# A transformer layer on eight cores: rope one block later with three buffers, held-back down weights, and a projection begun beside the last blocks

## What was changed

In the first plan a group is roped two blocks after it ended in place of one (`lag`), with three buffers in place of two for `raw` and `xsw`. The first two groups of the projection are issued beside the last two blocks (one group in the second plan); the projection goes through six PSUM banks in place of four. The transfers of the weights of down from the eighth piece on wait until all four parts of hT are read back (first plan alone).

```diff
+        self.lag = 2 if self.ahead else 1
+        self.nraw = self.lag + 1
...
-        self.raw = [A.alloc(kw // 2, BF16) for _ in range(2)]
-        self.xsw = [A.alloc(kw // 2, BF16) for _ in range(2)]
+        self.raw = [A.alloc(kw // 2, BF16) for _ in range(P.nraw)]
+        self.xsw = [A.alloc(kw // 2, BF16) for _ in range(P.nraw)]
...
+        def project(k):
+            f, t = k // P.nt, k % P.nt
+            if t == 0:
+                wait_piece(e, P, NA + NFP + f)
+            if k >= 6:
+                e.wait_ge(S["a_se"], k - 5)
+            elif k < 2:
+                e.wait_ge(S["a_u"], len(P.units) - 1 + k)
+            else:
+                e.wait_ge(S["a_ex"], P.nw)
+            if f == 0:
+                e.wait_ge(S["a_y"], P.nw - P.nb + ((t + 1) * P.tw + 127) // 128)
+            w = M.ringB[(NFP + f) % P.nrb][:].rearrange("p (c d) -> p c d", d=128)
+            for yc in range(NF):
+                mm = e.matmul(ps[(4 + k) % 6][:, 0:P.tw], w[:, yc, :], M.yav[:, yc, t * P.tw:(t + 1) * P.tw],
+                              start=(yc == 0), stop=(yc == NF - 1))
+            mm.then_inc(S["p_pj"])
...
         if P.ahead:
             turn_p(P.nw - 2)
-        values(P.nw - 2)
-        turn_p(P.nw - 1)
+            project(0)
+            values(P.nw - 2)
+            project(1)
+            turn_p(P.nw - 1)
+        else:
+            values(P.nw - 2)
+            project(0)
+            turn_p(P.nw - 1)
         values(P.nw - 1)
-        for k in range(16 * P.nt):
...
+        for k in range(P.nt - 1, 16 * P.nt):
+            project(k)
...
-                if r >= 2:
-                    e.wait_ge(S["v_t1"], r - 1)
-                    e.wait_ge(S[f"dSW{r % 2}"], 32 * (r // 2))
-                e.copy(M.raw[r % 2][:, 0:cols], bank[:, 0:cols]).then_inc(S["a_u"])
+                b = r % P.nraw
+                if r >= P.nraw:
+                    e.wait_ge(S["v_t1"], r - P.nraw + 1)
+                    e.wait_ge(S[f"dSW{b}"], 32 * (r // P.nraw))
+                e.copy(M.raw[b][:, 0:cols], bank[:, 0:cols]).then_inc(S["a_u"])
...
-            if w:
-                for u in P.early[w - 1] + P.late[w - 1]:
+            if w >= P.lag:
+                for u in P.early[w - P.lag] + P.late[w - P.lag]:
                     if u in P.rope_no:
                         rope(P.rope_no[u])
...
                     fc, q = P.down[b - 16 - NGU]
                     src = wd[4 * fc + q]
+                    if P.ahead and b - 16 - NGU == P.nrb:
+                        for i in range(4):
+                            e.wait_ge(S[f"dHR{i}"], 16)
```

More of the change, by code:

```diff
@@ L55 @@
     *[f"dA{i}" for i in range(7)], *[f"dB{i}" for i in range(8)],
-    "p_u", "a_u", "dSW0", "dSW1", "v_t1", "v_t2", "v_ro",
+    "p_u", "a_u", "dSW0", "dSW1", "dSW2", "v_t1", "v_t2", "v_ro",
     "p_s", "v_mx", "v_nm", "a_ex", "v_rc", "v_nr", "p_t", "a_te", "p_pv", "a_y",
@@ L175, in windows @@
         self.early, self.late = [], []
-        slot_of = {u: -2 for u in range(self.nstart)}
+        slot_of = {u: -3 for u in range(self.nstart)}
         pos = spent = due = 0
@@ L201, in windows @@
             for u in self.needed(w):
-                assert slot_of[u] <= w - 2, (self.p, w, u, slot_of[u])
+                assert slot_of[u] <= w - 1 - self.lag, (self.p, w, u, slot_of[u])
             assert slot_of[self.value_unit(w)] <= w + 1, (self.p, w)
@@ L400, in swap @@
             e.wait_ge(S["a_u"], u + 1)
-            if r >= 2:
[L402 to L406, removed]
+            if r >= P.nraw:
+                e.wait_ge(S["v_t2"], r - P.nraw + 1)
+            b = r % P.nraw
+            e.dma_start(out=M.xsw[b][0:64, 0:cols], in_=M.raw[b][64:128, 0:cols]).then_inc(S[f"dSW{b}"], 16)
+            e.dma_start(out=M.xsw[b][64:128, 0:cols], in_=M.raw[b][0:64, 0:cols]).then_inc(S[f"dSW{b}"], 16)
         e.dma_start(out=M.id[:], in_=ident[:]).then_inc(S["dID"], 16)
@@ L598, in prog_tensor @@
             steps(P.parts[w][1])
+        def project(k):
[15 more added lines that the diff above has]
+            mm.then_inc(S["p_pj"])
         if P.ahead:
             turn_p(P.nw - 2)
-        values(P.nw - 2)
-        turn_p(P.nw - 1)
-        values(P.nw - 1)
-        for k in range(16 * P.nt):
[L605 to L615, removed]
+            project(0)
[6 more added lines that the diff above has]
+            turn_p(P.nw - 1)
+        values(P.nw - 1)
+        for k in range(P.nt - 1, 16 * P.nt):
+            project(k)
         for m in range(P.nfill, P.npair):
@@ L623, in prog_tensor @@
                     e.wait_ge(S["v_h" if up else "a_si"], m - 2)
-                elif b == 2:
-                    e.wait_ge(S["a_se"], 16 * P.nt)
+                else:
+                    e.wait_ge(S["a_se"], max(k for k in range(16 * P.nt) if (4 + k) % 6 == 2 * b + up) + 1)
                 w = M.ringB[(n - NA) % P.nrb][:].rearrange("p (c d) -> p c d", d=128)
@@ L759, in prog_scalar, with leave_s @@
                 leave(u)
+        def leave_s(k):
+            e.wait_ge(S["p_pj"], k + 1)
+            if k >= 4:
+                e.wait_ge(S[f"dS{k % 4}"], 16 * (k // 4))
+            e.copy(M.s_stage[k % 4][:], ps[(4 + k) % 6][:, 0:P.tw]).then_inc(S["a_se"])
         if P.ahead:
@@ L786, in prog_scalar @@
         for k in range(16 * P.nt):
[L787 to L790, removed]
+            leave_s(k)
         for m in range(P.nfill, P.npair):
@@ L812, in rope @@
             e.wait_ge(S["a_u"], P.ropes[r] + 1)
-            e.tensor_tensor(M.t1[:, 0:n], M.raw[r % 2][:, 0:n], M.rcos[:, tok:tok + n], ALU.mult).then_inc(S["v_t1"])
-            e.wait_ge(S[f"dSW{r % 2}"], 32 * (r // 2 + 1))
-            e.tensor_tensor(M.t2[:, 0:n], M.xsw[r % 2][:, 0:n], M.rsin[:, tok:tok + n], ALU.mult).then_inc(S["v_t2"])
+            b = r % P.nraw
+            e.tensor_tensor(M.t1[:, 0:n], M.raw[b][:, 0:n], M.rcos[:, tok:tok + n], ALU.mult).then_inc(S["v_t1"])
+            e.wait_ge(S[f"dSW{b}"], 32 * (r // P.nraw + 1))
+            e.tensor_tensor(M.t2[:, 0:n], M.xsw[b][:, 0:n], M.rsin[:, tok:tok + n], ALU.mult).then_inc(S["v_t2"])
             if h >= 3:
```

## What the kernel has to compute

```
# x: (4, 2048, 2048); 16 heads of 128; inner width of the feed-forward part 8192
xn = layernorm(x)                                    # no weights, eps 1e-5
q, k, v = split(xn @ w_atten.T)
q, k = rope(q), rope(k)                              # pairs of neighbouring features are rotated
att = softmax(causal(q @ k.T / sqrt(128)))
s = (att @ v) @ w_proj.T
h = silu(xn @ w_gate) * (xn @ w_up)
h = keep the 2 largest of every 4 of h, by magnitude
g = silu(h @ w_down)
out = x + s * g
```

## Where the time went without the edit

| | |
|---|---|
| time, median of 3 runs | 2286.63 us (2286.38 to 2288.36) |
| the profiled execution: time | 2289.17 us |
| the profiled execution: span of the slowest core | 2287.6 us |
| spans of the even cores | 2284.9, 2281.8, 2287.6, 2276.0 us |
| spans of the odd cores | 2157.0, 2154.0, 2157.0, 2155.2 us |
| TensorE matmuls busy (share of the span) | 2174.0 us (95%) |
| VectorE busy | 857.2 us (37%) |
| ScalarE busy | 658.2 us (29%) |
| chain that ended last: TensorE, DMA, VectorE | 81%, 9%, 5% |
| of the chain: swaps (arena<-arena), read-back of hT | 6%, 2% |
| one read-back of hT, 2304 KB, issue to landing (median) | 27.6 us |

### Profiler output for the unedited kernel

The page is one execution under the profiler, slowest core; times in us unless marked ns, Lnnn a source line. Parts: engine busy times, 40 slices in busy tenths (PEclk is TensorE's granted clock), DMA queues, the critical chain, the costliest instruction groups (busy, mean ns, idle before and its releaser), DMA issues.

```text
span 2287.6 us, 41276 instructions; the slowest of 8 cores (2154.0 to 2287.6 us)
## 1 busy us (share of the span) xinstructions
PE 2174.0 (95%) x14640; PEld 1361.1 (60%) x14640; DVE 857.2 (37%) x1543; ACT 658.2 (29%) x1442; POOL 138.0 (6%) x260
## 2 busy tenths in 40 slices
PE   4889899898989999999999999999999899999998
PEld 3566566665656666666666666666665466666665
DVE  5567666576530044433333444444433011100111
ACT  4445455554551122222222222222222000000000
POOL 1000000000000000000000000000000000000000
PEclk8999999999999999999999999999999899999999
DMA  9332423223336634434434444445444975555561
GB/s 242 67 62 56 78 54 69 55 56 68 58 61 140 146 60 74 66 65 74 72 59 74 71 80 95 78 93 95 79 85 88 249 163 117 121 121 128 128 135 43
DMA packets 95201, 213.13 MB, mean 93 GB/s; under 512 B 11154, under 2 KB 60306, under 8 KB 93330
## 3 DMA queue, kind: packets, MB, share of 16 engines
q0 software_dynamic: 36864, 134.23, 35.1%
q1 hardware_dynamic: 57490, 75.79, 10.6%
q10 hardware_dynamic: 640, 0.39, 0.1%
HBM read 306.84 MB, written 28.31 MB: 147 GB/s over the span
## 4 chain that ended last, share of the span: by engine, by line
PE 81%; DMA 9%; DVE 5%; issue 3%; ACT 1%; SPq 1%; DVEq 0%; ACTq 0%
PE ps L628 42%; PE ps L646 20%; DMA arena<-arena 6%; PE ps L613 5%; PE ps L506 5%; PE ps L494 4%; DMA arena<-d_hT 2%; DVE arena L870 1%; PE ps L571 1%; PE ps L559 1%; PE ps L482 1%; DMA arena<-xN 1%; DVE arena L815 1%; PE ps L544 1%; SPq L403 1%
## 5 line engine op out<-in xcount | busy, mean ns | idle before, releaser
L628 PE MATMUL ps<-arena 128*128 128x384 bf16 x5952 | 967.4, 326 | 0.0
L628 PEld LDWEIGHTS ps<-arena 128*128 128x128 bf16 x5952 | 582.4, 98 | 384.8
L646 PE MATMUL ps<-arena 128*128 128x384 bf16 x3072 | 503.8, 328 | 12.7 <-DMA arena<-d_hT 10.1
L646 PEld LDWEIGHTS ps<-arena 128*128 128x128 bf16 x3072 | 301.6, 98 | 214.8 <-issue 18.2
L948 DVE TENSOR_TENSOR arena<-arena,ps 128x384 f32<-128x384 f32 x186 | 102.9, 553 | 698.7 <-PE ps L628 672.1
L506 PE MATMUL ps<-arena 128*128 128x384 bf16 x1536 | 283.3, 330 | 0.3
L781 ACT ACTIVATE arena<-arena 128x384 f32<-128x384 f32 x192 | 100.3, 522 | 607.5 <-DVE arena L948 607.5
L955 DVE TENSOR_TENSOR arena<-arena 128x384 f32<-128x384 f32 x48 | 26.8, 559 | 441.3 <-ACT arena L799 441.3
L506 PEld LDWEIGHTS ps<-arena 128*128 128x128 bf16 x1536 | 144.2, 99 | 79.9 <-issue 5.2
L799 ACT ACTIVATE arena<-ps 128x384 f32<-128x384 f32 x48 | 23.6, 491 | 490.0 <-PE ps L646 490.0
L752 ACT ACTIVATE arena<-ps,arena 128x128 f32<-128x128 f32 (+2 forms) x144 | 114.7, 796 | 146.5 <-DVE arena L883 139.1
(11 more groups left out here) (51 smaller groups left out, 1207.3 us busy)
## 6 DMA issues: line engine op xcount, KB each, us to landing
arena<-wgu POOLq DMA_DIRECT2D x128, 512.0 KB, 6.1
arena<-wd POOLq DMA_DIRECT2D x64, 512.0 KB, 5.9
arena<-wqkv POOLq DMA_DIRECT2D x48, 512.0 KB, 5.9
arena<-xN SPq DMA_DIRECT2D x9, 1024.0 KB, 13.6
d_s<-arena SPq DMA_DIRECT2D x48, 192.0 KB, 2.8
d_hT<-arena SPq DMA_DIRECT2D x24, 384.0 KB, 5.9
arena<-d_hT SPq DMA_DIRECT2D x4, 2304.0 KB, 27.6
arena<-d_s SPq DMA_DIRECT2D x48, 192.0 KB, 5.2
```

The source lines that it names most:

```text
L628: mm = e.matmul(ps[2 * b + up][:, 0:P.tw], w[:, f, :], M.xn_own[:, f, t * P.tw:(t + 1) * P.tw], start=(f == 0), stop=(f == NF - 1))
L646: mm = e.matmul(ps[P.nt * (fc % P.fcs) + t][:, 0:P.tw], w[:, j, :], M.hT[16 * q + j][:, t * P.tw:(t + 1) * P.tw], start=(q == 0 and j == 0 ...
```

## Expected

The even cores set the time, with TensorE the limit nearly everywhere, so only its idle gaps can be won. Terms of 28, 9, 9 and 3 us sum to 49 us, less a few for new waits: 2240 us, range 2226 to 2262.

## Measured

Faster: a run takes 2.9% less time than it did.

The changed kernel takes 2219.93 us (median of 4 runs, 2218.86 to 2221.28), the kernel before beside it 2286.51 us: a ratio of 0.971 with a 95% interval of 0.9693 to 0.9727, or 66.6 us less. In the profiled execution the even cores now span 2215.4 to 2218.2 us, the odd ones 2150.5 to 2156.8 us, as before.

What follows compares the result with a forecast made beforehand.

Steps and rivals of the forecast that it cites:

- 28 us in the blocks of queries: Blocks of queries, even cores: roping one block later with a third buffer removes most of TensorE's 39.2 us division wait; 28 us.
- 9 us in the tail of the attention: Last two blocks: two early projection groups fill TensorE's idle time, two more banks remove the 2.5 us staging wait; 9 us.
- 12 us in down: Start of down: holding back its weights wins 9 us of the 10.1 us hT wait, and 3 us for granted clock.
- the main term: Blocks of queries: later roping ends most of VectorE's 61.2 us swap wait and TensorE's division wait; 28 us.
- the first term: Blocks of queries: most of TensorE's 39.2 us wait for VectorE's division goes, some returning at ScalarE's copies; 28 us.
- 10 us for two groups of the projection: Last two blocks: two projection groups, 16 matmuls of 0.33 us each, put 10 us of work into TensorE's idle time.
- the staging wait: Projection: TensorE's 2.5 us wait for the staging copy would be removed by two more PSUM banks.
- the core's own weights as the competition of the read-back: Start of down: TensorE waited 10.1 us for hT while down's weights competed at 179 GB/s; holding them wins 9 us.
- 15.7 us for a piece of weights: Down: held-back weights are still early, because seven pieces of about 15.7 us each lie in the ring.
- The way to a slower kernel that the prediction named: Blocks: later ropes hold the three buffers, ScalarE's copies and TensorE's banks wait in 144 blocks; near 2300 us, slower 0.05.

## Afterwards

### Why the prediction was right in kind and too small

The prediction was 2240 us (2226 to 2262) from a sum of 49 us, less a few: 28 us in the blocks of queries, 9 us in the tail of the attention, 12 us in down. The measured time is 2219.9 us. The signs, the stages and the mechanism of the main term were right; the size of that term was not.

**The main cause.** 52.5 of the 69.4 us on the slowest core came from the blocks of queries, because VectorE no longer stands, in program order, at a rope whose swap has not landed (61.2 us of such waits before, 8.7 us after). Three runs carry it. With the rope's distance and buffers changed alone the kernel took 2225.8 us in place of 2285.0; with the third buffer alone it stayed where it was (ratio 0.9998), VectorE still waiting 59.9 us; with the old distance and a rope that needs no swap it took 2228 to 2229 us. What has to go is the wait for the transfer, and one block more of distance hides it.

**The step that failed: 28 us for the blocks.** The prediction took TensorE's 39.2 us of waiting for the division, expected most of it to go, and took off some of it for waits that would come back at ScalarE's copies. Nothing came back, and the stage gained 52.5 us. In the blocks the wait for the division went from 39.2 us to none, while the waits for ScalarE stayed as they were (5.0 us before and after at the scores, 4.2 and 4.5 us at the values). And the wait row itself understates what a stall costs: for the same matmuls TensorE's busy time in the blocks fell by 12.8 us, from 538.9 to 526.0. Part of that is the clock: three stretches of 20 us in the blocks had a granted clock of 0.91 or 0.92 before and none has after, and the busy time of the two large groups, keys and queries and values, fell by 2.8 and 1.5 us. The rest is what the matmuls' rows count as busy beside a gap: the weight loads show a longer one. Their idle time over the whole stage in front of the turning (first line) and the values, before:

```profile
PEld ps L559 <- issue: 49.5, 42, 4.0
PEld ps L571 <- issue: 28.6, 69, 0.7
```

and after, values first:

```profile
PEld ps L573 <- issue: 26.7, 62, 0.7
PEld ps L561 <- issue: 0.5, 2, 0.3
```

The gap in front of the turning was 49.5 us in 42 pieces there, where the matmuls' row says 39.2 us in 30. The 49.0 us of it that went, with 4.3 us of the large groups' busy time, are about the 52.5 us that the stage gained. The Trainium skill says, in "Perfetto Trace Analysis", section "Identifying the Most-Contended Engine", that the busy share of matmuls is not a good measure of how near TensorE is to its peak, since pipelined matmuls look smaller in a trace, and names the busy share of the weight loads as one to use in its place. The trace agrees: for the same work in the blocks the weight loads' busy time changed by 1.5 us (373.3 to 371.9), the matmuls' by 12.8 us.

**The tail: 9 us forecast, 3.7 us on the slowest core, about 1 us by the runs.** Three errors. The prediction took over half of the 20 us that TensorE lacked between 500 and 700 us to lie in the last two blocks; from the last group beside the blocks to the end of the projection's first stop (658.6 to 680.5 us) it lacked 6.2 us (15.7 of 21.9 us busy), while 9.0 of the 20 us were waits for the division, which the first term had counted. It worked out 10 us for two groups of the projection from 0.33 us a matmul, which is how long one lasts and not how far apart they start: 44 groups took 115.8 us, so a group is 2.6 us and two are 5.3. And the staging wait, which six banks were to remove, is 3.2 us after 2.5: ScalarE goes through six activations first, from 616.5 to 630.1 us, before it copies the first group, and TensorE again runs four groups ahead (12.1 us) and stops. Two of the six banks were already filled by the groups issued early, so the limit was moved and not lifted.

**Down: 12 us forecast, 12.9 us measured, for half the stated reason.** The prediction named the core's own weights as the competition of the read-back. That is a cause: with the weights held back and nothing else changed the kernel went from 2285.1 to 2273.4 us and the wait to nothing. (The prediction's 15.7 us for a piece of weights has the same slip as the 0.33 us a matmul: 64 pieces took 501.0 us, 7.8 us each, so the seven in the ring last 55 us and not 110. That was still enough; TensorE waits for no weight of down in the changed kernel.) But in the changed kernel most of it would have come without the hold. The slowest core's read-back met that of its odd core within a microsecond (1779.6 and 1780.5 us), and the faster blocks move it 57 us ahead: with the rope's distance and buffers changed alone, down took 503.8 to 504.5 us on the even cores in place of 511.1 to 514.9, though nothing in it was changed. With the odd cores alone made later by some 54 us of useless work the wait fell from between 7.0 and 10.6 us to between 2.9 and 4.9 us and the kernel from 2285.1 to 2277.6 us. Either removes most of the wait, and the second then finds little left: without the hold the changed kernel takes 2222.6 to 2226.4 us, some 5 us more and not 13.

The way to a slower kernel that the prediction named, ScalarE's copies waiting for the three buffers, did not occur: their wait for the rope's first product is 3.3 us after 2.5 us.

What stays open: the split of the 12.8 us of busy time between the clock and the gaps is read from the traces and was not taken apart by a run; what the weight pieces do to the swaps that land late is read from one trace alone; and the worth of the early projection, about 1 us, is below what the times can tell.

### What to carry to other kernels

When an engine that works in order waits for a transfer that was issued shortly before and lands late now and then (here 2.6 or 5.7 us after the copy), move the consumer one turn of the loop further and give it the one buffer more that this needs; the buffer alone does nothing. Take the price of such stalls on TensorE from the gaps between the weight loads and from the length of the whole stage, not from the wait rows alone, and the time of a group from a long run of groups, not from the mean of one matmul. A wait for memory may belong to the neighbour: look at what the core beside it moves in the same microseconds before charging it to one's own traffic, and expect that two cures for one wait don't add up.

### What the runs showed of the hardware that was not expected

Half of hT is read back by every core at the start of down, in the kernel before by even and odd cores at the same time, and the read-backs slow each other: 261 and 250 GB/s when both read back, 289 GB/s on the even core while the odd one moved 105. With all four odd cores some 54 us later, the longest of a core's four transfers took 33 to 34 us from issue to landing on the even cores in place of 40 to 43, and 28 to 29 us in place of 32 to 34 on the odd ones. Adding that work to the cores with time to spare made the kernel some 8 us faster. As the odd cores were delayed together, it is not shown whether the core that shares the sequence does it or the others too. The Trainium skill, "HBM Reference", section "Specifications (TRN2)", says that the two cores of a memory domain share its bandwidth; the runs here show that the cores slow each other, and none shows that this bandwidth is what they lack.

While both read back, TensorE of the slowest core stood twice for hT, for 6.0 and 4.1 us, and its granted clock fell to the lower of its two levels (1.2 in place of 2.4 GHz) in each gap: the 3 us from 1800 us, with no matmul, show 0.50, and so do the next 3, with 8 matmuls where 3 us at 1.00 hold 20. Over the 51 us the mean was 0.87, where the same stage of the changed kernel has 1.00.
